# Coefficient transposes ahead of the first moments, in a two-layer interaction network

### What is the reference?

```python
e = jnp.stack([tbl_0[ids[:, 0]], ..., tbl_31[ids[:, 31]]], axis=1)   # (512, 32, 64)

def _cin_layer(X, prev_x, W, b):
    bsz, m, d = X.shape
    h = prev_x.shape[1]
    x_i = jnp.einsum('bmd,bhd->bmhd', X, prev_x).reshape(bsz, m * h, d)
    x_i = jnp.einsum('oc,bcd->bod', W, x_i) + b[None, :, None]
    return x_i
prev_x, cin_outs = X, []
for W, b in ((W0, b0), (W1, b1)):          # W0 (128, 1024), W1 (128, 4096)
    x_i = _cin_layer(X, prev_x, W, b)
    cin_outs.append(x_i.sum(axis=2))
    prev_x = x_i
z = jnp.concatenate(cin_outs, axis=1)
h = jnp.concatenate([z, dense_ctx], axis=1)
h = jnp.maximum(h @ W_top1 + b_top1, 0.0)
h = jnp.maximum(h @ W_top2 + b_top2, 0.0)
y = h @ W_top3
```

### What does the change do?

All 18 groups of coefficient transposes now stand ahead of the first moments and use four banks in turn; ScalarE copies out 13 of them and VectorE 5. The slots of the coefficients are ordered by halves of fields, so that the halves can be folded in steps, each as soon as its products are there, and the moments read their operand in two pieces. VectorE takes over 8 of the 64 copies of coefficient products. The transposes of the first chunk's groups 0, 1 and 2 stand behind the products 25, 48 and 63, and that of group 3 behind the coefficient transposes. The near weights are loaded ahead of the small tensors. Of the contraction, 28, 24 and 24 tiles instead of 10, 8 and 8 stand ahead of the next chunk's last transpose, and 6 or 7 instead of 9 or 10 in each of its steps.

```diff
 VORDER = [*[("cross", m) for m in range(HF, F)], *[("near", m) for m in range(HF)],
-          *[("cross", m) for m in range(HF)], *[("near", m) for m in range(HF, F)]]
-
-DSTART = (0, 2, 4, 7, 9, 11, 13, 16, NDT)
+          *[("near", m) for m in range(HF, F)], *[("cross", m) for m in range(HF)]]
+V_BY_DVE = (24, 26, 28, 30, 48, 50, 52, 54)
+X_BEHIND_V = {25: 0, 48: 1, 63: 2}
+
+DORDER = (*range(9, 17), *range(9), 17)
+D_BY_DVE = (9, 11, 13, 15, 17)
-TILES = {1: (10, 9, 9, 9, 9, 9), 2: (10, 10, 10, 9, 9, 9), 3: (10, 10, 10, 9, 9, 9)}
-AHEAD, BEHIND = (10, 8, 8), 12
+TILES = {1: (7, 6, 6, 6, 6, 6), 2: (7, 7, 7, 7, 7, 6), 3: (7, 7, 7, 7, 7, 6)}
+AHEAD, BEHIND = (28, 24, 24), 12
...
# VectorE
+            v_copies(0, F)
+            wait_v(dve, F)
+            move(1, False, 0, HF)
+            dve.wait_ge(moved, 1)
+            move(1, True, 0, HF)
+            v_copies(F, 2 * F)
+            wait_v(dve, 2 * F - NS)
+            move(0, False, 0, NS)
+            dve.wait_ge(moved, 3)
+            move(0, True, 0, NS)
+            wait_v(dve, 2 * F)
+            dve.wait_ge(moved, 4)
+            move(0, False, NS, HF)
+            dve.wait_ge(moved, 5)
+            move(0, True, NS, HF)
+            for i in D_BY_DVE:
+                coefficients_out(i)
...
# ScalarE
-            act.dma_start(NEAR[:, 0, NT:NN], b0).then_inc(near_in, 16)
+            for dst, src in ((NEAR[:, :, 0:NT], near_a), (NEAR_B[:, :, 0:NT], near_b), (NEAR[:, 0, NT:NN], b0)):
+                act.dma_start(dst, src).then_inc(near_in, 16)
...
+            for n in range(2 * F):
+                if n not in V_BY_DVE:
+                    act.wait_ge(v_mm, n + 1)
+                    v_out(copy, n).then_inc(v_act, 1)
+                if n in X_BEHIND_V:
+                    x_out(act, copy, 0, X_BEHIND_V[n], 0)
+                    x_out(act, copy, 0, X_BEHIND_V[n], 1).then_inc(x_act, 1)
+            for i, n in enumerate(DORDER):
+                if i not in D_BY_DVE:
+                    act.wait_ge(dt_mm, i + 1)
                     slot = coefficient_slot(n)
-                    copy(slot, bank[pair_bank["d", 0, n]][:, 0:slot.shape[1]]).then_inc(pair_act, 1)
+                    copy(slot, bank[i % 4][:, 0:slot.shape[1]]).then_inc(dt_act, 1)
...
# TensorE
                 mm(bank[n % 4][:, 0:pairs.shape[1]], W1T[:, m, :], pairs, start=True, stop=True).then_inc(v_mm, 1)
+                if n in X_BEHIND_V:
+                    x_group(0, X_BEHIND_V[n])
...
+            for i, n in enumerate(DORDER):
+                if i == 0:
+                    wait_v(pe, 2 * F)
+                    pe.wait_ge(moved, 2)
                 if n == 0:
-                    pe.wait_ge(moved, 4)
...
+                    pe.wait_ge(moved, 6)
+                if i >= 4:
+                    wait_coefficients(i - 3)
+                for k in range(min(4, NN - 4 * n)):
+                    last = transpose(bank[i % 4][:, k * P:(k + 1) * P], D[:, 4 * n + k].rearrange("p q m -> p (q m)"), ident[:, :])
                 last.then_inc(dt_mm, 1)
...
-            for g in range(NG):
-                x_group(0, g)
+            x_group(0, NG - 1)
...
                 if n == 0:
-                    pe.wait_ge(v_ev, 2 * F)
+                    wait_coefficients(NDT)
...
                             last = mm(bank[2 * (n % 2) + h][F * q:F * q + F, i * CW:i * CW + CW],
                                       XT[lo:lo + BP, c % 2, KB * k + i, NS:NS + F],
-                                      PP[lo:lo + BP, n // 2 % PPS, k % 2 * KB + i, q * CW:q * CW + CW], start=True, stop=True)
+                                      pp[:, :, q * 2 * BW:(q + 1) * 2 * BW], start=True, stop=True)
```

More of the change, by code:

```diff
@@ L54 @@
 VORDER = [*[("cross", m) for m in range(HF, F)], *[("near", m) for m in range(HF)],
-          *[("cross", m) for m in range(HF)], *[("near", m) for m in range(HF, F)]]
-DSTART = (0, 2, 4, 7, 9, 11, 13, 16, NDT)
+          *[("near", m) for m in range(HF, F)], *[("cross", m) for m in range(HF)]]
[3 more added lines that the diff above has]
+D_BY_DVE = (9, 11, 13, 15, 17)
 WARM = 10
 XPAIR = {1: 0, 3: 1, 5: 2}
-TILES = {1: (10, 9, 9, 9, 9, 9), 2: (10, 10, 10, 9, 9, 9), 3: (10, 10, 10, 9, 9, 9)}
-AHEAD, BEHIND = (10, 8, 8), 12
+TILES = {1: (7, 6, 6, 6, 6, 6), 2: (7, 7, 7, 7, 7, 6), 3: (7, 7, 7, 7, 7, 6)}
+AHEAD, BEHIND = (28, 24, 24), 12
 XFIELDS = F // NG
 LAYER = {6: "h1", 7: "h2"}
-def coefficient_groups(j):
-    return range(DSTART[j], DSTART[j + 1])
 def bank_uses():
     uses = [(("x", 0, g), 4 + g % 2) for g in range(NG)]
[L75 to L80, removed]
+    later = []
+    for c in range(NC):
         for j in range(NJ):
-            if j in LAYER:
+            if c and j in LAYER:
                 later.append((LAYER[j], c - 1, 0))
@@ L85, in bank_uses @@
                 later.append(("x", c + 1, XPAIR[j]))
-        later.append(("y", c - 1, 0))
+        if c:
+            later.append(("y", c - 1, 0))
         if c < NC - 1:
@@ L160, in build @@
         cross_sum, near_sum, b_sum = sem("cross_sum"), sem("near_sum"), sem("b_sum")
-        v_mm, v_ev = sem("v_mm"), sem("v_ev")
+        v_mm, v_act, v_dve = sem("v_mm"), sem("v_act"), sem("v_dve")
         moved = sem("moved")
-        dt_mm = sem("dt_mm")
-        pair_act, pair_dve = sem("pair_act"), sem("pair_dve")
+        dt_mm, dt_act, dt_dve = sem("dt_mm"), sem("dt_act"), sem("dt_dve")
+        pair_act = sem("pair_act")
         x_mm, x_act, x_dve = sem("x_mm"), sem("x_act"), sem("x_dve")
@@ L173, in build @@
         pair_uses = bank_uses()
-        pair_bank, pair_out, pair_before, last_use, counts = {}, {}, {}, {}, {pair_act: 0, pair_dve: 0}
+        pair_bank, pair_out, pair_before, last_use, layers_out = {}, {}, {}, {}, 0
         for use, to in pair_uses:
@@ L178, in build @@
                 _, c, g = use
-                pair_out[use] = [(x_act, NG * c + g + 1)] + ([(x_dve, NG * (c - 1) + g + 1)] if c else [])
-            else:
-                by = pair_dve if use[0] == "d" and use[2] % 2 else pair_act
-                counts[by] += 1
-                pair_out[use] = [(by, counts[by])]
+                pair_out[use] = [(x_act, NG * c + g + 1)]
+                if c or g == NG - 1:
+                    pair_out[use].append((x_dve, NG * (c - 1) + g + 2))
+            else:
+                layers_out += 1
+                pair_out[use] = [(pair_act, layers_out)]
             if to in last_use:
@@ L196, in x_out, with wait_v @@
             return last
+        def wait_v(engine, n):
+            dve_has = len([i for i in V_BY_DVE if i < n])
+            engine.wait_ge(v_act, n - dve_has)
+            if dve_has:
+                engine.wait_ge(v_dve, dve_has)
         def wait_out(engine, use):
@@ L200, in wait_out, with v_out @@
                 engine.wait_ge(done, count)
+        def v_out(copy, n):
+            what, m = VORDER[n]
+            src = bank[n % 4]
+            if what == "near":
+                return copy(D[:, :, :, m].rearrange("p n q -> p q n"),
+                            src[:, 0:NQ * NN].rearrange("p (q n) -> p q n", q=NQ))
+            if m < HF:
+                return copy(FX[:, m, :], src[:, 0:NX])
+            return copy(FX[:, m, :].rearrange("p (j a) -> p a j", a=HF), src[:, 0:NX].rearrange("p (a j) -> p a j", a=HF))
         def coefficient_slot(n):
@@ L256, in _ @@
             dve.wait_ge(near_in, 48)
-            for q, n in ((0, HF), (1, 0)):
-                v.tensor_tensor(NEAR[:, q::2, n:NT], NEAR[:, q::2, n:NT], NEAR_B[:, q::2, n:NT], ALU.add).then_inc(near_sum, 1)
+            other, other_b = [t[:, 0, 0:NT].rearrange("p (g n) -> p g n", g=2)[:, :, HF:] for t in (NEAR, NEAR_B)]
+            v.tensor_tensor(other, other, other_b, ALU.add).then_inc(near_sum, 1)
+            v.tensor_tensor(NEAR[:, 1:, 0:NT], NEAR[:, 1:, 0:NT], NEAR_B[:, 1:, 0:NT], ALU.add).then_inc(near_sum, 1)
             dve.wait_ge(small_in, 96)
@@ L261, in _, with move @@
             v.tensor_scalar_mul(b64[:, 1:2], b1s[:, :], float(DE)).then_inc(b_sum, 1)
-            def move(half, second):
+            def move(half, second, f0, f1):
                 m0, base = (0, HF * NX) if half else (HF, 0)
                 turn = 1 if half else -1
[L268 to L275, removed]
-                            continue
[L277 to L281, removed]
+                for s in range(1 if second else 0, NS):
+                    start = f0 - turn * s if second else f0
+                    wrap = (-turn * s) % HF
+                    cuts = {start % HF, (start + f1 - f0 - 1) % HF + 1, wrap, 0, HF}
+                    cuts = sorted(cuts)
+                    for j0, j1 in zip(cuts, cuts[1:]):
+                        field = (j0 + turn * s) % HF if second else j0
+                        if not f0 <= field < f1:
+                            continue
+                        q, n = s // 2, (2 * half + s % 2) * TB + j0
+                        d = in_main(D_AT + n * P + q * F + m0, [[P, j1 - j0], [1, HF]])
```

(95 more changed lines are left out.)

### What does the profiler show before the change?

The page is one execution under the profiler, slowest core; times in us unless marked ns, Lnnn a source line. Parts: engine busy times, 40 slices in busy tenths (PEclk is TensorE's granted clock), DMA queues, the critical chain, the costliest instruction groups (busy, mean ns, idle before and its releaser), DMA issues.

```text
span 382.3 us, 11267 instructions
## 1 busy us (share of the span) xinstructions
PE 265.9 (70%) x5169; PEld 211.4 (55%) x5169; DVE 121.5 (32%) x228; ACT 129.2 (34%) x275; POOL 125.0 (33%) x134
## 2 busy tenths in 40 slices
PE   7652299453218494838677575959589899998997
PEld 7320078221006271617565463838388798988896
DVE  1000024760004161602723140500626635772001
ACT  4421189900004151503223131413136454554102
POOL 5777300677750707160614334060700000000000
PEclk9755579855556667766859595976869999999999
DMA  7911000011110101010100100010100000000000
GB/s 204 291 25 27 17 3 0 11 27 27 25 24 2 26 7 26 5 29 2 19 12 12 20 10 21 7 26 2 25 7 3 5 3 3 4 5 5 2 0 2
DMA packets 8657, 9.27 MB, mean 24 GB/s; under 512 B 4225, under 2 KB 5121, under 8 KB 8610
## 3 DMA queue, kind: packets, MB, share of 16 engines
q0 software_dynamic: 4096, 4.20, 5.6%
q1 hardware_dynamic: 2562, 4.03, 3.3%
q10 hardware_dynamic: 1952, 0.32, 0.5%
HBM read 8.54 MB, written 0.00 MB: 22 GB/s over the span
## 4 chain that ended last, share of the span: by engine, by line
PE 65%; issue 23%; another core or an unknown queue 5%; ACT 4%; DVE 3%; POOL 0%; POOLq 0%; DVEq 0%
PE psum L555 25%; PE psum L576 18%; PE psum L514 7%; PE psum L524 4%; ACT main L370 3%; PE psum L594 3%; PE psum L571 2%; DVE main L284 2%; PE psum L534 1%; PE psum L583 1%; PE psum L501 1%; DVE PP L332 1%; PE psum L588 1%; PE psum L589 1%
## 5 line engine op out<-in xcount | busy, mean ns | idle before, releaser
L239 POOL DMA_INDIRECT XG<-in_tbl,idx x128 | 124.3, 971 | 151.6 <-PE psum L534 112.2
L555 PE MATMUL psum<-PP,main 64*32 64x80 f32 x4096 | 99.5, 257 | 81.7 <-issue 76.4
L370 ACT ACTIVATE main<-psum 128x640 f32<-128x640 f32 (+2 forms) x136 | 77.2, 604 | 175.3 <-PE psum L555 120.6
L555 PEld LDWEIGHTS psum<-PP,main 64*32 64x32 f32 x4096 | 65.8, 114 | 113.6 <-issue 104.9
L332 DVE TENSOR_TENSOR PP<-psum,main 128x1024 f32<-128x1024 f32 (+1 forms) x72 | 76.2, 1100 | 60.8 <-ACT psum L370 60.0
L576 PE MATMUL psum<-main,coef 128*128 128x128 f32 x552 | 73.8, 294 | 2.3 <-issue 2.3
L576 PEld LDWEIGHTS psum<-main,coef 128*128 128x128 f32 x552 | 69.5, 207 | 5.1 <-issue 3.3
L514 PE MATMUL psum<-main 128*128 128x276 f32 (+1 forms) x128 | 39.5, 460 | 23.6 <-issue 13.0
L514 PEld LDWEIGHTS psum<-main 128*128 128x128 f32 x128 | 25.9, 217 | 36.9 <-issue 24.6
L300 DVE COPY coef<-psum 128x512 f32<-128x512 f32 (+1 forms) x9 | 5.8, 649 | 72.6 <-PE psum L524 72.6
L284 DVE TENSOR_TENSOR main<-main,coef 128x64 f32<-128x64 f32 (+7 forms) x66 | 13.4, 281 | 46.4 <-ACT main L370 46.3
(11 more groups left out here) (38 smaller groups left out, 86.3 us busy)
## 6 DMA issues: line engine op xcount, KB each, us to landing
main<-in_w1t SPq DMA_DIRECT2D x8, 256.0 KB
XG<-in_tbl,idx POOLq DMA_INDIRECT x128
WT<-in_wt SPq DMA_DIRECT2D x2, 512.0 KB
W0Z<-in_w0z SPq DMA_DIRECT2D x1, 512.0 KB
main<-in_near_a ACTq DMA_DIRECT2D x1, 136.0 KB
main<-in_near_b ACTq DMA_DIRECT2D x1, 136.0 KB
main<-in_cross_a SPq DMA_DIRECT2D x1, 128.0 KB
main<-in_cross_b SPq DMA_DIRECT2D x1, 128.0 KB
```

Source lines behind the costliest of these rows:

```text
L239: pool.indirect_dma_start(out=XG[:, f, :], out_offset=None, in_=tables[f], in_offset=bass.IndirectOffsetOnAxis(ap=idx[:, c, f:f + 1], axis=0),
L370: return a.activation(dst, src, ACT.Copy)
L555: last = mm(bank[2 * (n % 2) + h][F * q:F * q + F, i * CW:i * CW + CW], XT[lo:lo + BP, c % 2, KB * k + i, NS:NS + F], PP[lo:lo + BP, n // ...
```

### What were the times without the change?

| | before |
|---|---|
| median of 3 runs | 382.21 us (381.79 to 383.95) |
| the profiled execution | 384.1 us |
| its span | 382.3 us |
| PE matmul busy | 265.9 us (70%) |
| PE weight load busy | 211.4 us (55%) |
| VectorE, ScalarE busy | 121.5 us, 129.2 us |
| GpSimd busy | 125.0 us |
| mean granted TensorE clock | 0.772 |
| chain that ended last | PE 65%, issue 23%, unknown queue 5%, ACT 4%, DVE 3% |

### What did the forecast say?

Instruction issue while GpSimd gathers was taken as the bound. Moments start 27 us later, but the first chunk ends at 164 us, a gain of 16 us; less 3 us for tiles, about 13 us: 369 us, range 353 to 385.

### Faster or slower?

Change in run time: -4.5%.

The changed kernel takes 368.15 us (median of 10 runs, 363.04 to 370.25) against 384.09 us before (median of 10 runs, 381.47 to 386.15): the ratio is 0.9549, with a 95% interval of 0.9496 to 0.9601. A few executions of a kernel take over 1.5% longer than its fastest one, and the ratio goes by the others, so that it is not quite the quotient of the two medians. The profiled execution took 365.8 us, its span is 364.0 us.

The account below looks back on a forecast made before the run.

Parts of the forecast that it names:

- The gathers stop PE's issue: From 90 to 110 us, beside the second chunk's gathers, PE gets through only 17 matmul instructions, at half clock.
- They cost less beside the coefficient stage than beside the moments: 24 of 32 gathers, about 30 us, move from many short PE instructions to few long ones, in runs of eight.
- The start of the moments: First moments near 105 us, 27 us later: about 8 us for gathers beside products, some 20 us for 18 coefficient transposes.
- The first chunk: From first moments to chunk end: 62 us less about 15 for transposes, plus 4 and 8: 59 us, to 164 us.
- The tiles: More contraction tiles ahead of the next chunk's last transpose, where VectorE waits for it: 3 us taken off the gain.
- The way to the other side: Gathers hold 40 coefficient products at half clock, 52 us instead of 21, ending at 388 us; chance of slower 0.16.

### Why was the prediction right, and where it missed?

The main cause of the gain is the place of 24 gathers. GpSimd's gathers hold PE up: with the gathers of chunks two to four left out, the kernel before took 267.6 us instead of 387.9 us in the same set of runs, and from 90 to 110 us PE got through 656 matmul instructions instead of 17. That run differs from the kernel before in nothing else but the counts that PE waits for. The change frees the gathers of the second chunk one group at a time, during the coefficient stage. With only that done to the kernel before, the ratio to the unchanged kernel's time is 0.953 (0.9441 to 0.9619), the same as the 0.9549 of the whole change; with only that undone in the kernel after, it is 1.003 (0.9989 to 1.0072). Moving the coefficient transposes, folding in steps, the copies by VectorE and the tiles bring nothing together that can be measured.

Point by point:

- **The gathers stop PE's issue.** The prediction read this from the stretch in which PE got through 17 instructions at half clock while GpSimd gathered. It holds, as the run without them shows. The low clock goes with it but is not what stops PE: in the kernel with all 32 gathers behind the coefficient transposes, PE got through 3 instructions in the last 10 us beside gathers at clock 0.50, and 255 in the next 10 us without them at 0.55. The clock has a smaller share of its own: with the later gathers left out, PE got through 403 in 10 us at 1.00. ScalarE is held as well: in the kernel before it sat idle for 14.8 us ahead of its first copy of moments, which began at 94.4 us, although the trace has the 64 instructions of that batch started by 81.6 us.
- **They cost less beside the coefficient stage than beside the moments.** The prediction gave as the reason that the stage has few and long PE instructions. The sizes are 28.6 us for 24 gathers beside the moments (first chunk 92.3 us with them, 63.7 without) and 9.5 us beside the coefficient stage (first moments at 95.4 us with them, 85.9 without). That is 1.2 and 0.4 us each; by their starts only 20 gathers change sides, which gives 1.4 and 0.5 us. The net, 19.1 us, is about the gain. That few and long instructions are the reason is argued and not shown, as no run changed the instructions alone. The rows agree with it: from 50 to 60 us PE got through 41 instructions of coefficient products with seven gathers beside them, and through 41 in the same stretch before, without gathers. The length of a run is a second reason, but only in this stage: with the same 24 gathers in one run instead of three, the ratio was 0.9731 (0.9666 to 0.9795) instead of 0.9549. Beside moments a gather costs the same in short and long runs. The second chunk, with four runs of eight, took 83.7 us, and 43.0 us with the later gathers left out, 1.27 us for each of 32; the first chunk, with a run of 28 and three of eight, took 102.0 and 35.4 us, 1.28 us for each of 52. So a gather in a run of eight goes from about 1.3 us to 0.4 or 0.5 us by its place, an estimate from these sizes, and for 20 to 24 gathers that is as much as the gain; by the ratios, one long run would have lost over a third of it. The prediction named the runs of eight, but put no price on them.
- **The start of the moments** was forecast near 105 us and came at 95.4 us. The sum added 8 us for gathers beside the last coefficient products and 20 us for the 18 groups of transposes. The 20 us are a misreading: they count 69 matmuls in two passes, 138 instructions, where the trace has 69 instructions in all, which come to 10 us at the prediction's own rate of eight per 1.17 us. Without gathers beside them they took 8.8 us (69.0 to 77.8 us, with the gathers started behind them), and 16.4 us beside gathers (75.1 to 91.5 us). The products ended only 4.0 us later than before (72.5 against 68.6 us). And the transposes started while VectorE was still folding the last fields (to 79.0 us), so that part of the 9.3 us that lay before between the end of the products (68.6 us) and the first moments (77.9 us) was saved.
- **The first chunk** was forecast at 59 us and took 63.7 us. The same misreading is in it: 15 us were taken off for transposes that left the chunk. With the transposes ahead and all gathers where they were, the chunk took 92.3 us instead of 102.0, 9.7 us less. The two misses have opposite signs; the chunk ended at 159.1 us instead of the forecast 164 us, a gain of 20.7 us there instead of 16. That the total of 369 us lies within 1 us of the median is luck in part: it starts from 382.2 us for the kernel before, whose median over ten runs is 384.1 us, and takes off 13 us, where the medians differ by 15.9 us.
- **The tiles** of the contraction moved ahead of each next chunk's last transpose were to cost 3 us. The profile after is 2.4 us longer behind the first chunk (204.9 against 202.4 us, before rounding), but with the old split put back in the kernel after the ratio was 0.9565 (0.9457 to 0.9674), no better. The step that named the split as a cost is not supported, though the interval, some 4 us to either side, doesn't exclude it. In that trace the fourth chunk took 43.3 us, against 44.3 us with the new split and 41.0 us before the change; where the remaining 2.3 us come from stays open.
- **The way to the other side** was that gathers would hold the coefficient products at half clock for 40 products. They didn't: from 50 to 70 us the granted clock was 0.95 of full speed (0.94 before), that is nearly all at the upper level of 2.4 GHz, and PE was busy for 18.0 of the 20 us. With one run of 24 the granted clock fell to 0.59 from 70 to 90 us, with PE busy for 8.2 us, so the danger was real, but showed only in the long run. Its price was also summed wrongly: 40 products at half clock add 31 us in place of the 8 us in the sum, which makes 392 us and not 388.

The stretches of the kernel after (PE, PEld, DVE, ACT, POOL busy, clock, DMA share, GB/s) show the first two runs of eight beside coefficient products, and the fourth beside moments:

```profile
50.00:60.00 10.00, 10.00 (x41) 7.87 (x39) 6.75 (x26) 8.45 (x17) 6.41 (x7) 0.89 0.11 22
60.00:70.00 10.00, 7.99 (x33) 5.59 (x34) 4.02 (x17) 7.15 (x17) 5.30 (x6) 1.00 0.07 13
...
90.00:100.00 10.00, 4.98 (x65) 3.29 (x66) 8.21 (x16) 3.54 (x9) 5.34 (x6) 0.50 0.08 15
100.00:110.00 10.00, 6.69 (x204) 4.75 (x203) 2.68 (x3) 3.21 (x6) 2.33 (x3) 0.50 0.08 15
```

With seven gathers beside them, 41 instructions of coefficient products keep PE busy for the whole 10 us. From 90 to 100 us, with six beside them, PE gets through 65 instructions of transposes and moments, and is busy for half of the time.

What remains open is the way in which a gather holds up the issue of other engines. The Trainium skill, "Runtime: NRT & Kernel Launch", section "Instruction fetch mechanics", says that an engine's instructions are fetched in blocks of 16 KiB, 256 instructions, by a DMA queue of its own, and that the cost of crossing from one block to the next is mostly hidden. The sizes agree: the larger instruction queue of the profile has 41 packets and 0.67 MB, 16 KB each. But late in a run of 32 gathers PE goes on by single instructions some 2.8 us apart, not by blocks, so that a late block alone does not explain it, and no run here separates fetching from the passing of semaphores, or GpSimd's work on a gather from the small transfers that it starts.

### What carries over to other kernels?

Where an engine sits idle for "issue" and its clock falls, lay GpSimd's row over it: a stream of indirect DMAs can hold up instructions that don't need its data (1.2 to 1.4 us for each gather beside short matmuls here, 0.4 to 0.5 us for each beside long ones in runs of eight). Then the transfer that frees a buffer is worth placing by what its follower will collide with, and, beside long instructions, in small groups with pauses. Before a large rearrangement is credited with its gain, do its smallest part alone: here three groups of transposes, moved ahead, were the whole gain of 4.5%.

### What did the runs show of the hardware that was not expected?

- PE's rate falls in the course of a run. In a run of 32 gathers behind the coefficient transposes, PE got through 53, 12, 8 and 3 matmul instructions in four stretches of 10 us, although GpSimd issued gathers at an even 1.25 us all along. Late in it PE issued one matmul about every 2.8 us:

```profile
112.24 0.29 PE L576 MATMUL psum<-PP,main 64*32 64x80 f32 x1 [2.51 <-issue]
115.04 0.29 PE L576 MATMUL psum<-PP,main 64*32 64x80 f32 x1 [2.51 <-issue]
117.84 0.28 PE L576 MATMUL psum<-PP,main 64*32 64x80 f32 x1 [2.51 <-issue]
...
124.14 1.18 PE L576 MATMUL psum<-PP,main 64*32 64x80 f32 x52 [0.36 <-issue]
```

These rows are the timeline of the kernel after with all its 32 gathers in one run; the run ends near 119 us, and at 124 us PE is back to 52 instructions in 1.18 us, some 5 us after GpSimd's last gather. The price in time per gather does not grow with it beside moments (1.27 us in runs of eight, 1.28 us with the run of 28), as most of PE's time is lost almost from the start: after the first 42 instructions of the moments, in 1.3 us, the timeline has 12 in the next 8.7 us.

- Little of this looks like bandwidth: in the slowest of those stretches the DMA engines moved 26 GB/s and were busy for 15% of the time.
